# Attention over pairs of heads: the fourth coarse pass after q, k and V, and the transpose of the maxima after the sums

## The edit

In the order of a round on TensorE, k of pair n+2 and V move up behind q; the fourth coarse pass follows them; the product with V, split in two halves before, is one block behind that; and the transpose of the maxima comes last, after the sums. VectorE takes the low part of k ahead of the fourth maximum. For that, k gets a PSUM bank of its own, q and k four buffers each instead of two, and V two instead of one. The loop runs over sequences with the eight pairs of one written out (8 peeled, 6 turns of 8, 8 peeled), the weights of a pair are read from their table instead of from copies that DMA made each round, and the table of the gate has storage of its own.

```diff
         def loops(eng, body):
-            for n in range(PEELED):
-                body(n, n % 2)
-            with eng.Fori(PEELED // 2, PAIRS // 2 - 1) as i:
-                body(i * 2, 0)
-                body(i * 2 + 1, 1)
-            body(PAIRS - 2, 0)
-            body(PAIRS - 1, 1)
+            for hp in range(HP):
+                body(0, hp)
+            with eng.Fori(1, B - 1) as b:
+                for hp in range(HP):
+                    body(b, hp)
+            for hp in range(HP):
+                body(B - 1, hp)
...
             def project_k(b, hp):
...
+                else:
+                    pe.wait_ge(s["exp_done"], TT * (m - 2) + 3)
+                    project_qk(1, b, hp, KB).then_inc(s["k_done"], 1)
...
# TensorE, one round
-                scores(n, j, 0)
+                scores(b, hp, 0)
                 next_coarse(0)
-                scores(n, j, 1)
+                scores(b, hp, 1)
                 if before_former:
-                    project_out(n - 2)
+                    project_out(*shifted_pair(b, hp, -2))
                 next_coarse(1)
-                scores(n, j, 2)
-                scores(n, j, 3)
+                scores(b, hp, 2)
+                scores(b, hp, 3)
                 next_coarse(2)
                 if project:
-                    project_q(n + 2, (n + 2 - j) // 2, j)
+                    project_q(*shifted_pair(b, hp, 2))
+                    project_k(*shifted_pair(b, hp, 2))
+                if hp % 2 == 0:
+                    project_v(b, hp)
+                next_coarse(3)
                 if former:
-                    times_v(n - 1, 1 - j, 0)
-                    times_v(n - 1, 1 - j, 1)
-                next_coarse(3)
-                if project:
-                    project_k(n + 2, j)
-                if j == 0:
-                    project_v(n)
+                    for c in range(TT):
+                        times_v(*shifted_pair(b, hp, -1), c)
+                sum_probs(n)
                 if ahead:
                     transpose_max(n + 1)
-                if former:
-                    times_v(n - 1, 1 - j, 2)
-                    times_v(n - 1, 1 - j, 3)
-                sum_probs(n)
...
# VectorE, one round (its head, z_part, zT_part, next_maximum(0), is unchanged)
                 next_maximum(2)
                 if project:
-                    q_part(n + 2, j)
+                    q_part(n + 2, hp + 2)
+                    k_part(n + 2, hp + 2)
                 next_maximum(3)
-                if project:
-                    k_part(n + 2, j)
                 if ahead:
                     diag_part(n + 1)
```

More of the change, by code:

```diff
@@ L45, in attention_moe_kernel @@
     EPS = 1e-5
-    PEELED = 8
     SPLIT_AT = (1, 2, 4, 5)
@@ L76, in attention_moe_kernel @@
         w2_raw = acc_half.rearrange("p (e c d) -> p e c d", e=NE, c=FC)
-        wqk_cur = [sb(f"wqk_cur{j}", [P, 2, 2, P], F32R) for j in range(2)]
-        wo_cur = sb("wo_cur", [P, 2, P], F32R)
+        gate_tab = sb("gate_tab", [P, 2, P], F32R)
         xT_cur = sb("xT_cur", [P, 2, S], F32R)
-        q_pair, k_pair = ([sb(f"{n}_pair{j}", [P, 2, S], F32R) for j in range(2)] for n in "qk")
+        QB = 4
+        q_pair, k_pair = ([sb(f"{n}_pair{j}", [P, 2, S], F32R) for j in range(QB)] for n in "qk")
         neg_max = sb("neg_max", [P, 2, DK], F32R)
@@ L86, in attention_moe_kernel @@
         ones_r = sb("ones_r", [P, P], F32R)
-        v = sb("v", [P, 2, TT, 2, DK])
+        v = [sb(f"v{u}", [P, 2, TT, 2, DK]) for u in range(2)]
         probs_sum = sb("probs_sum", [P, 2, S])
@@ L101, in attention_moe_kernel @@
         COARSE, MISC, Z = 4, 6, 7
-        g_hi = [pair[j][:] for pair in (q_pair, k_pair) for j in range(2)]
-        g_lo = [sb(f"g_lo{j}", [P, 2, S], F32R)[:] for j in range(4)]
+        KB = 0
+        g_hi = [q_pair[j][:] for j in range(QB)]
+        g_lo = [k_pair[j][:] for j in range(QB)]
         GB = len(g_hi)
@@ L112, in attention_moe_kernel @@
         select_e = z_split[:].rearrange("p a s -> p (a s)").rearrange("p (e m) -> p e m", e=NE)
-        logitT, sumT = (v[:, j].rearrange("p t h v -> p (t h v)") for j in range(2))
+        logitT, sumT = (v[0][:, j].rearrange("p t h v -> p (t h v)") for j in range(2))
         free, carved = probs_even[:].rearrange("p h t s -> p (h t s)"), [0]
@@ L150, in attention_moe_kernel @@
             xT_done xT_hi_done xT_lo_done acc_set acc_half acc_late
-            wo_cur_in xT_cur_in
+            xT_cur_in
             q_done k_done vT_done q_hi_done q_lo_done k_hi_done k_lo_done v_done
@@ L162, in attention_moe_kernel @@
         s = {n: sem(n) for n in names}
-        wqk_cur_in = [sem(f"wqk_cur_in{j}") for j in range(2)]
         w_sem = [sem(f"w_in{k}") for k in range(4)]
@@ L183, in loops, with pair, shifted_pair @@
         def loops(eng, body):
-            for n in range(PEELED):
-                body(n, n % 2)
-            with eng.Fori(PEELED // 2, PAIRS // 2 - 1) as i:
-                body(i * 2, 0)
-                body(i * 2 + 1, 1)
-            body(PAIRS - 2, 0)
-            body(PAIRS - 1, 1)
+            for hp in range(HP):
[5 more added lines that the diff above has]
+                body(B - 1, hp)
+        def pair(b, hp):
+            return b * HP + hp
+        def shifted_pair(b, hp, by):
+            return b + (hp + by) // HP, (hp + by) % HP
         def chunks(eng, body):
@@ L203, in late_sequences @@
         def late_sequences(n):
-            if isinstance(n, int) and n in (PEELED - 2, PEELED - 1):
-                return range(B // 2 + (n - PEELED + 2) * B // 4, B // 2 + (n - PEELED + 3) * B // 4)
+            if isinstance(n, int) and n in (HP - 2, HP - 1):
+                return range(B // 2 + (n - HP + 2) * B // 4, B // 2 + (n - HP + 3) * B // 4)
             return ()
@@ L252, in _, with load_xT @@
                 load_x(b)
[L254 to L265, removed]
+            def load_xT(b):
+                wait_apart(sp, (s["vT_done"], b * HP // 2))
+                sp.dma_start(bits(xT_cur[:]), bits(xT[:, b])).then_inc(s["xT_cur_in"], DMA)
             def flatten_sums(n):
@@ L295, in _, with body @@
             load_xT(0)
[L297 to L302, removed]
+            def body(b, hp):
+                n = pair(b, hp)
                 if isinstance(n, int) and n == 1:
@@ L312, in body @@
                     sp.dma_start(w2_raw, w2_dram).then_inc(s["experts_in"], DMA)
-                if j == 0 and not is_first(n):
-                    load_xT(n)
+                if hp == HP - 1 and not past(b, 1):
+                    load_xT(b + 1)
                 if not is_first(n):
                     flatten_sums(n - 1)
[L317 to L320, removed]
                     store_recip(n - 1)
@@ L342, in _ @@
             spread_recip(PAIRS - 1)
-            load_wo(PAIRS - 1)
             sp.wait_ge(s["acc_done"], 2 * HP)
@@ L385, in add_probs, with body @@
                     nc.gpsimd.tensor_tensor(probs_sum[:], left, probs[j][:, :, c, :], ALU.add).then_inc(s["added"], 1)
-            def body(n, j):
-                add_probs(n, j)
+            def body(b, hp):
+                n = pair(b, hp)
+                add_probs(n, hp % 2)
                 if isinstance(n, int) and n - 1 in SPLIT_AT:
@@ L398, in _ @@
             loops(pool, body)
-            pool.wait_ge(s["k_done"], PAIRS)
-            nc.gpsimd.memset(bits(gate_tab), 0.0).then_inc(s["gate_set"], 1)
+            nc.gpsimd.memset(bits(gate_tab[:]), 0.0).then_inc(s["gate_set"], 1)
             def rstd_part(sem_in, sem_out, mvs, v, r, b):
@@ L465, in product, with project_qk, project_q @@
                 return nc.tensor.matmul(dst, ll, rh, start=False, stop=stop)
[L467 to L477, removed]
+            def project_qk(which, b, hp, bank):
+                w = [w_tab[:, hp, which, part, :] for part in range(2)]
+                return product(psum[:, bank, :], w, [xT[:, b, part, :] for part in range(2)])
+            def project_q(b, hp):
+                m = pair(b, hp)
+                pe.wait_ge(s["w_split"], 1)
                 if isinstance(m, int) and m < 3:
@@ L486, in project_q, with project_k, project_v @@
                     pe.wait_ge(s["acc_done"], m - 3)
-                project_qk(0, m, j).then_inc(s["q_done"], 1)
-            def project_k(m, j):
+                project_qk(0, b, hp, MISC).then_inc(s["q_done"], 1)
+            def project_k(b, hp):
+                m = pair(b, hp)
+                pe.wait_ge(s["w_split"], 2)
                 if isinstance(m, int) and m < 2:
[L491 to L501, removed]
+                    pe.wait_ge(s["q_hi_done"], m + 1)
+                    pe.wait_ge(s["q_lo_done"], m + 1)
+                    project_qk(1, b, hp, MISC).then_inc(s["k_done"], 1)
+                else:
+                    pe.wait_ge(s["exp_done"], TT * (m - 2) + 3)
+                    project_qk(1, b, hp, KB).then_inc(s["k_done"], 1)
+            def project_v(b, hp):
+                m = pair(b, hp)
```

(113 more changed lines are left out.)

5 lines of the change are left out of this document (1 added, 4 removed).

## What the kernel has to compute

```python
q = einsum('bsd,hdk->bhsk', x, w_q); k = ...; v = ...
scores = einsum('bhqk,bhmk->bhqm', q, k) / sqrt(64)
weights = softmax(scores)
z = einsum('bhqm,bhmk->bhqk', weights, v)
x = layernorm(x + (x + concat_heads(z) @ w_o))
logits = x @ gate_w                      # top 2 of 8, softmax over the two
h = silu(einsum('bsd,edf->ebsf', x, w1))
out = sum over experts of combine * (h @ w2)
x = layernorm(x + out)
```

## The kernel as it stood

| | before |
|---|---|
| median of 3 runs | 1224.7 us |
| the profiled execution's own time, its span | 1226.91 us, 1225.1 us |
| TensorE busy | 1123.2 us (92%) |
| VectorE busy | 781.6 us (64%) |
| GpSimd busy | 645.7 us (53%) |
| ScalarE busy | 606.1 us (49%) |
| mean granted TensorE clock | 0.973 |
| two rounds of the loop on TensorE, from scores to scores (606.54 to 634.22 us) | 27.68 us |
| their first round, without V (606.54 to 619.98 us) | 13.44 us |
| first matmul of a projection of q or k after a coarse pass, the two that follow it | 0.50 us, 0.40 us |

### Its profile

The page is one execution under the profiler, slowest core; times in us unless marked ns, Lnnn a source line. Parts: engine busy times, 40 slices in busy tenths (PEclk is TensorE's granted clock), DMA queues, the critical chain, the costliest instruction groups (busy, mean ns, idle before and its releaser), DMA issues. The chain is left out here.

```text
span 1225.1 us, 19684 instructions
## 1 busy us (share of the span) xinstructions
PE 1123.2 (92%) x5912; PEld 657.5 (54%) x5912; DVE 781.6 (64%) x1106; ACT 606.1 (49%) x744; POOL 645.7 (53%) x313
## 2 busy tenths in 40 slices
PE   4898999999999999999999999999995788988886
PEld 3554555555555555555555555555543666766664
DVE  5565766666666666666666666666644676677764
ACT  4454644445544545445444445445442556655653
POOL 0465555544554455544555445544563466566655
PEclk8899999999999999999999999999997899999999
DMA  7213122111222121211212111211211000000000
GB/s 171 74 53 105 62 74 65 65 60 65 69 69 78 61 73 61 69 60 61 73 64 83 60 69 65 69 60 61 73 53 39 1 9 18 18 18 17 9 9 18
DMA packets 71163, 69.84 MB, mean 57 GB/s; under 512 B 30816, under 2 KB 49248, under 8 KB 71136
## 3 DMA queue, kind: packets, MB, share of 16 engines
q1 hardware_dynamic: 71136, 69.50, 17.4%
HBM read 23.07 MB, written 2.36 MB: 21 GB/s over the span
## 5 line engine op out<-in xcount | busy, mean ns | idle before, releaser
L993 DVE TENSOR_REDUCE neg_max<-psum 128x2 fp32r<-128x1024 f32 x256 | 312.8, 1222 | 97.5 <-PE psum L519 97.4
L547 PE MATMUL psum<-q_pair,k_pair 64*128 64x512 f32 x1536 | 228.4, 402 | 2.2 <-DVE xT L972 2.2
L385 POOL TENSOR_TENSOR probs_sum<-probs_even 128x1024 f32<-128x1024 f32 x32 | 76.9, 2402 | 222.3 <-ACT probs_even L834 222.3
L385 POOL TENSOR_TENSOR probs_sum<-x_tok 128x1024 f32<-128x1024 f32 x32 | 76.8, 2400 | 215.9 <-ACT x_tok L834 215.9
L547 PEld LDWEIGHTS psum<-q_pair,k_pair 64*128 64x128 f32 x1536 | 141.4, 186 | 78.7 <-issue 54.1
L385 POOL TENSOR_TENSOR probs_sum<-probs_sum,probs_even 128x1024 f32<-128x1024 f32 x64 | 152.6, 2384 | 5.8 <-ACT probs_even L834 0.4
L385 POOL TENSOR_TENSOR probs_sum<-probs_sum,x_tok 128x1024 f32<-128x1024 f32 x64 | 151.7, 2370 | 5.9 <-ACT x_tok L834 0.4
L834 ACT ACTIVATE probs_even<-psum 128x1024 f32<-128x1024 f32 x128 | 127.7, 1025 | 51.2 <-PE psum L553 47.4
L834 ACT ACTIVATE x_tok<-psum 128x1024 f32<-128x1024 f32 x128 | 127.8, 1026 | 47.3 <-PE psum L553 43.6
L519 PE MATMUL psum<-k_pair,q_pair 64*128 64x512 f32 x512 | 119.7, 463 | 8.7 <-DVE neg_max L993 8.4
L1184 DVE TENSOR_TENSOR x_tok<-x_tok,psum 128x1024 f32<-128x1024 f32 x64 | 77.9, 1217 | 77.2 <-PE psum L708 48.8
(11 more groups left out here) (120 smaller groups left out, 1908.7 us busy)
## 6 DMA issues: line engine op xcount, KB each, us to landing
xT_cur<-xT SPq DMA_DIRECT2D x32, 512.0 KB, 3.0
recip<-recip_scratch SPq DMA_DIRECT2D x128, 128.0 KB, 2.8
wqk_cur<-w_tab SPq DMA_DIRECT2D x63, 256.0 KB, 2.3
wo_cur<-w_tab SPq DMA_DIRECT2D x64, 128.0 KB, 2.0
x_tok<-L_attn_x_dram SPq DMA_DIRECT2D x8, 256.0 KB, 5.2
sums_flat<-sums SPq DMA_DIRECT2D x128, 2.0 KB, 1.8
probs_even<-acc SPq DMA_DIRECT2D x8, 256.0 KB, 2.3
out_dram<-probs_even SPq DMA_DIRECT2D x8, 256.0 KB, 2.3
```

The lines of the kernel that those rows point to most:

```text
L385: nc.gpsimd.tensor_tensor(probs_sum[:], left, probs[j][:, :, c, :], ALU.add).then_inc(s["added"], 1)
L547: nc.tensor.matmul(psum[:, 2 * (t % 2) + h, :], k_pair[j][rows, kp, keys], q_pair[j][rows, qp, :], start=(kp == 1), stop=False)
L993: nc.vector.tensor_reduce(neg_max[:, :, t], psum[:, COARSE:COARSE + 2, :], AX.X, ALU.max, negate=True).then_inc(s["max_done"], 1)
```

## A guess before measuring

The prediction took TensorE to bound the loop; 40 us of new waits less 20 us saved made the kernel 20 us slower, 1244 us, range 1222 to 1260.

## Timing with the edit

The edit cost 0.76% of the run time.

The changed kernel takes 1235.16 us (median of 5 runs, 1233.69 to 1238.82) against 1224.97 us for the kernel before (now the median of 5 runs): a ratio of 1.0076, 95% interval 1.0051 to 1.0101, so 10 us or 0.8% slower. The profiled execution of the changed kernel took 1238.82 us, its span is 1236.7 us, and its mean granted TensorE clock is 0.977, as before (0.973).

A forecast was written before the change was run, and what follows sets the result against it.

The forecast's parts named there:

- TensorE bounds the loop: In the loop's steady part: TensorE works almost without a break, two rounds taking 27.68 us.
- only 0.43 us ahead of the transpose is left to win there: In the round without V: the one wait left in the steady part, 0.43 us ahead of the transpose of the maxima.
- The order saves 20 us: On TensorE: the vanished transpose wait and one change of matmul shape less save 20 us together.
- 14 from that wait: Ahead of the transpose: it now follows 4.5 us of other matmuls, so 0.43 us vanish from 32 rounds, 14 us.
- 6 from a change of matmul shape: At the product with V: its second entry goes, an estimated 0.1 us a round, together 6 us.
- The order costs 40 us: From transpose to second coarse pass: a 4.2 us chain, wanted at 3.57; some 0.6 us wait in 64 rounds, about 40 us.
- The DMA copies of weights lay off the path: Weight copies made by DMA: they lay off the path, and so does their removal; no time was put on it.
- the sum is 40 less 20: Whole kernel: 40 us of cost less 20 us saved makes it 20 us slower, 1244 us; chance of slower 0.74.

## Review

### Why the prediction was wrong in its sum, and right in its main cause

The main cause of the 10 us by which the kernel became slower is the place of one operation of VectorE. The transpose of the maxima is now TensorE's last work in a round; the diagonal made from it stands ahead of z in VectorE's program, so z, which could have started when its product ended, waits behind it, and the output projection and the second coarse pass of the next round wait for z. With z taken ahead of the diagonal and nothing else changed, the kernel took 1197.4 us instead of 1235.2, 37.8 us less. The rest of the change saved time: 20.2 us by the new order apart from that wait, and 6.6 us by what it does besides the order, for which the prediction had put nothing.

The gaps in 38 rounds of the loop show where each part lies (medians, for whole rounds means; us from the start of one block of matmuls to the start of the next; "old order" is the changed kernel with the order of before on TensorE and VectorE, "z first" the changed kernel with z taken ahead of the diagonal):

| stretch of a round | before | after | old order | z first |
|---|---|---|---|---|
| last matmul of the second scores to the output projection | 0.46 | 0.92 | 0.34 | 0.33 |
| output projection to the second coarse pass | 0.87 | 0.94 | 0.94 | 0.90 |
| first scores' diagonal matmuls to the next | 0.23 | 0.34 | 0.23 | 0.34 |
| third coarse pass to q | 0.40 | 0.33 | 0.33 | 0.33 |
| q and k, with their waits, round without V | 2.30 | 1.57 | 2.28 | 1.58 |
| product with V | 3.64 | 3.48 | 3.64 | 3.48 |
| whole round without V | 13.45 | 13.21 | 13.32 | 12.58 |
| whole round with V | 14.21 | 14.70 | 14.11 | 14.04 |

Point by point:

- *TensorE bounds the loop, and only 0.43 us ahead of the transpose is left to win there.* The first half holds: TensorE was busy 4.3 us less after the change and the kernel still slower, by the gaps between its blocks. The wait was larger than that row says. Before, the last matmul of k and the transpose started 0.83 us apart, where 0.23 us lie between the starts of k's last two matmuls; so 0.60 us were lost at a row that names 0.43. The two matmuls of k (the transpose's row has its start at 617.00):
```profile
615.94 0.39 PE L464 MATMUL psum<-xT,wqk_cur 128*128 x1
616.17 0.40 PE L465 MATMUL psum<-xT,wqk_cur 128*128 x1
```
The Trainium skill, in "Perfetto Trace Analysis" (Tensor Engine Instruction), says that the end of a matmul in a trace is estimated. The trace agrees, and idle time after a matmul is better read from start to start.
- *The order saves 20 us: 14 from that wait and 6 from a change of matmul shape.* The net of it was 20.2 us: the old order in the changed loop took 1217.6 us, the new order with the new wait taken out 1197.4. That the sum came out is in part luck, as both terms were larger and a third was left out. In the rounds of the loop q and k became 0.70 us shorter in every second round, some 22 us in 32 rounds, and the product with V, now one block, 0.16 us in each, some 10 us in 64; against that the first scores now wait for the diagonal, 0.16 us in each round, some 10 us. The 0.16 us at the product with V came with one change of matmul shape less, from the product's first half into the fourth coarse pass. The Trainium skill, "TensorEngine Tiling (Array Packing)", Key Properties, states that a change of tiling mode drains TensorE; the 0.16 us agree with it.
- *The order costs 40 us, about 0.6 us in each of 64 rounds, since the chain transpose, diagonal, z, high part, low part, maximum is 4.2 us long and the second coarse pass is wanted after 3.57.* This step held. The coarse pass started 4.24 us after the transpose, and 3.60 us after it with z taken ahead of the diagonal; that swap gave 37.8 us, and putting the transpose ahead of the sums gave 35.0 us. VectorE kept to its program's order: z's product had ended at 610.9 us of the trace, and z started at 612.64, behind the diagonal. The Trainium skill, "TensorE: Matmul & The Clock Gate" (Architectural detail: the array is 16× 32×32, not 1× 128×128), calls ScalarE's and VectorE's queues strict first in, first out; the trace agrees.
- *The DMA copies of weights lay off the path, and so does their removal; the sum is 40 less 20.* This is the step that failed: everything that the change does besides the order was given nothing. The changed loop with the order of before took 1217.6 us against 1224.1, 6.6 us less (ratio 0.994, 0.9916 to 0.9965). So the sum was 37.8 less 20.2 less 6.6, 11 us, where 40 less 20 was forecast. These three measured terms add up to 1235.2 less 1224.1 by the way they were taken, so the sum is no check on them; against the runs of the kernel before that stood beside it (1224.97 us) the changed kernel was 10 us slower, where 20 were forecast. The time of 1235.2 us lies inside the range of 1222 to 1260.

What gives those 6.6 us is settled only in part. In the steady rounds it is TensorE's entry into the projections, 0.12 us less ahead of the output projection and 0.07 us less ahead of q, with 0.07 us given back behind the output projection. The 0.12 us belong to the weight copies, or to the waits for them: with the copies put back beside a single V buffer the gap is 0.46 us again, with the single V buffer alone it is 0.35 us. So the copies, or the waits for them, did not lie off the path, though the net of it is small, some 3 us in 64 rounds as an estimate. The 0.07 us ahead of q came back with none of the parts that were put back. In the first rounds it is one of 14.1 us in the profile instead of 18.1; there, before, the sums' small transfers took 5.8 us to land where 1.8 us is the median of the run, with large loads under way at the same time.

With the weight copies and a single V buffer put back the kernel took 1221.4 us (ratio to the kernel before 0.9963, 0.9949 to 0.9978), with the single V buffer alone 1220.0 us (0.995, 0.9931 to 0.9968), with the reload of x in every second round alone 1218.6 us (0.9954, 0.9937 to 0.997). None of them brings the kernel before back. Copies and reload together, k's own PSUM bank, the extra buffers of q and k and the eight written-out rounds were not taken apart, so the cause of the rest stays open.

### What to carry to other kernels

When work moves to the end of a round on the bound engine, follow what it releases on the other engines to the first place where the bound engine waits for the result, and look at what stands behind it in their programs: an engine idle for over a third of the time cost 38 us here because one short operation waited at the head of its program. Price the whole diff, also the parts that look like housekeeping; here they were worth 6.6 us, over a third of the 17.6 us that the order lost. And where a new order saves and stalls at once, a run with the old order in the new surroundings and a run with the stall alone taken out give each term of the sum by itself.

### What was not expected of the hardware

Writing out eight rounds in a turn of the loop, where two were written before, cost little. With the order of before in that loop the first round of a turn took 14.24 us, where others like it took 14.08. In the changed kernel it took 14.97 us instead of 14.62, and 0.24 us of that is a longer wait ahead of the output projection.

The first turn's first round took 16.01 us in the changed kernel, but hardly any of the 1.4 us more is a price of the loop. VectorE has two further operations there, which double x into the accumulator (L1074). They stand between the diagonal and z, 1.28 us together, and TensorE's entry into the output projection comes 1.26 us later than in the rounds that follow:
```profile
149.36 0.69 DVE L994 TENSOR_TENSOR diag<-psum,block_mask 128x512 fp32r<-128x512 f32 x1 [1.84 <-PE psum L517]
149.96 1.28 DVE L1074 SCALAR_TENSOR_TENSOR acc<-xT,acc 128x512 f32<-128x512 f32 x2
151.16 0.68 DVE L1009 TENSOR_TENSOR zT<-psum,recip 128x512 f32<-128x512 f32 x1
```
With the order of before in that loop the same round took 14.21 us.

A change of matmul shape stayed near 0.1 us each time: the third coarse pass leads into a projection in 0.33 to 0.35 us in most rounds of the changed kernel, where a coarse pass followed by scores takes 0.23.
